# Last attention layer: value products of two steps issued together behind every even step

### What does this kernel compute?

```python
def _L3_conv_ref(x, w_proj, b_proj, w_out, b_out):
    NUM_HEADS = 8
    HEAD_DIM = 32
    SCALE = HEAD_DIM ** (-0.5)
    B, C, H, W = x.shape
    N = H * W
    tokens = x.reshape(B, C, N).transpose(0, 2, 1)
    qkv = (tokens @ w_proj + b_proj).reshape(B, N, NUM_HEADS, 3 * HEAD_DIM)
    q, k, v = jnp.split(qkv, 3, axis=-1)
    attn = jnp.einsum('bihd,bjhd->bijh', q, k) * SCALE
    attn = jax.nn.softmax(attn, axis=2)
    res = jnp.einsum('bijh,bjhd->bihd', attn, v).reshape(B, N, NUM_HEADS * HEAD_DIM)
    out = res @ w_out + b_out + tokens
    return out.transpose(0, 2, 1).reshape(B, C, H, W)
```

### What does the change do?

The value products of steps s-2 and s-1 both go behind the scores and maxima of an even step s, with the denominators directly behind them. An odd step then holds scores and score products for the maxima alone. The value products of step 30 move behind the loop, ahead of the first projection. No product, sum or buffer is added or dropped.

```diff
                 for c in maxima[HG:]:
                     row_max3(c)
-                if s:
+                if s and s % 2 == 0:
+                    weigh3(s - 2)
                     weigh3(s - 1)
                 for g in sums_at(s):
                     denominators(g)
                 if jt == ROWS_AT and n + 1 < BLK:
                     turn_max3(n + 1)
+            weigh3(STEPS3 - 2)
             project(0, 0, range(NG))
             denominators(len(SUMS) - 1)
```

### What did one profiled run look like?

The page is one execution under the profiler, slowest core; times in us unless marked ns, Lnnn a source line. Parts: engine busy times, 40 slices in busy tenths (PEclk is TensorE's granted clock), DMA queues, the critical chain, the costliest instruction groups (busy, mean ns, idle before and its releaser), DMA issues.

```text
span 345.4 us, 4860 instructions; the slowest of 8 cores (343.1 to 345.4 us)
## 1 busy us (share of the span) xinstructions
PE 332.0 (96%) x1883; PEld 232.6 (67%) x1883; DVE 237.5 (69%) x364; ACT 169.9 (49%) x313; POOL 142.2 (41%) x97
## 2 busy tenths in 40 slices
PE   8999999999999999998799999999999999999993
PEld 6888887889787878877599767745444454433341
DVE  2666789454956894635975389498777777728972
ACT  1442465310734653334874314566555476678920
POOL 0222556200015563001892625467656776760310
PEclk9999999999999999999999999999999999999999
DMA  6730000000000000000000034578000000000002
GB/s 206 265 87 1 2 0 3 0 0 2 0 2 0 2 2 0 0 2 0 0 2 3 0 99 114 129 174 200 21 0 2 0 1 2 0 4 0 0 32 91
DMA packets 7239, 12.49 MB, mean 36 GB/s; under 512 B 1616, under 2 KB 2832, under 8 KB 7216
## 3 DMA queue, kind: packets, MB, share of 16 engines
q1 hardware_dynamic: 6736, 11.64, 12.2%
q0 software_dynamic: 192, 0.39, 0.5%
q10 hardware_dynamic: 288, 0.15, 0.2%
HBM read 4.80 MB, written 1.05 MB: 17 GB/s over the span
## 4 chain that ended last, share of the span: by engine, by line
PE 80%; DVE 13%; ACT 4%; issue 1%; POOL 0%; ACTq 0%; DVEq 0%
PE banks L438 33%; PE banks L770 10%; PE banks L781 9%; PE banks L743 6%; PE banks L585 5%; PE banks L788 4%; PE banks L658 3%; DVE row_max L1277 2%; DVE full_max L1279 2%; DVE half_max L1381 2%; PE banks L704 2%; DVE turned L1285 2%; ACT probs L929 2%; PE banks L706 1%; DVE bias L1275 1%
## 5 line engine op out<-in xcount | busy, mean ns | idle before, releaser
L1381 DVE TENSOR_REDUCE half_max<-banks 128x1 f32<-128x512 f32 x96 | 59.4, 680 | 20.0 <-PE banks L743 20.0
L438 PE MATMUL banks<-turned,v_hi 128*128 128x512 f32 (+1 forms) x240 | 63.3, 353 | 0.0
L770 PE MATMUL banks<-turned 97*128 97x512 f32 x128 | 49.0, 424 | 0.3 <-ACT h L1036 0.3
L1094 POOL TENSOR_TENSOR rden<-den,neg_one 128x1 f32<-128x1 f32 x24 | 13.0, 540 | 81.6 <-ACT probs L929 81.6
L1096 POOL TENSOR_TENSOR probs<-probs,rden 128x1024 f32<-128x1024 f32 x24 | 45.4, 1894 | 1.9
L438 PEld LDWEIGHTS banks<-turned,v_hi 128*128 128x128 f32 x240 | 41.2, 189 | 5.8 <-issue 0.7
L770 PEld LDWEIGHTS banks<-turned 97*128 97x128 f32 x128 | 23.2, 188 | 28.6 <-issue 13.0
L438 PE MATMUL banks<-turned,v_lo 128*128 128x512 f32 (+1 forms) x120 | 41.7, 348 | 0.0
L929 ACT ACTIVATE probs<-banks,bias 128x1024 f32<-128x1024 f32 x24 | 26.8, 1118 | 29.2 <-DVE bias L1280 25.3
L743 PE MATMUL banks<-turned 96*128 96x512 f32 x96 | 39.6, 419 | 0.5 <-DVE half_max L1381 0.3
L1285 DVE TENSOR_TENSOR turned<-banks,turned 128x512 fp32r<-128x512 f32 x48 | 30.8, 682 | 12.4 <-ACT turned L935 12.4
(11 more groups left out here) (199 smaller groups left out, 637.5 us busy)
## 6 DMA issues: line engine op xcount, KB each, us to landing
turned<-u_lo SPq DMA_DIRECT2D x24, 64.0 KB, 2.0
turned<-v_lo SPq DMA_DIRECT2D x12, 128.0 KB, 2.3
turned<-v_hi SPq DMA_DIRECT2D x12, 128.0 KB, 2.3
turned<-u_hi SPq DMA_DIRECT2D x18, 64.0 KB, 2.0
xa<-in_x SPq DMA_DIRECT2D x2, 512.0 KB, 6.8
raw<-in_w SPq DMA_DIRECT2D x4, 256.0 KB, 5.4
raw<-in_w SPq DMA_DIRECT2D x2, 512.0 KB, 6.7
out<-xa SPq DMA_DIRECT2D x4, 256.0 KB, 2.7
```

The source lines that it names most:

```text
L438: ins = mm(dst, lhs[i], rhs[j], start=first and n == 0, stop=last and n == 2)
L770: mm(dst, stacks[g][1][0:ST + 1, jt // TCH, hd, tile(jt % TCH)], stacks[g][0][0:ST + 1, ch, hd, :], start=True, stop=True).then_inc(ring3_ ...
L1381: nc.vector.tensor_reduce(half_max[:, n % 2, m // NCH, m % NCH:m % NCH + 1], max_bank(c), AX_X, ALU.max).then_inc(max3_done, 1)
```

### What were the times without the change?

| what | value |
|---|---|
| median of 3 runs | 347.02 us (346.86 to 347.09) |
| profiled execution, its time | 347.27 us |
| profiled execution, span of the slowest core | 345.4 us |
| TensorE busy | 332.0 us (96%) |
| VectorE busy | 237.5 us (69%) |
| ScalarE busy | 169.9 us (49%) |
| GpSimd busy | 142.2 us (41%) |
| share of TensorE in the chain that ended last | 80% |

### Did it help?

Change in run time: +3.0%.

The kernel became slower: 358.57 us (median of 4 runs, 357.27 to 358.73) against 347.05 us (of 4 runs too), a ratio of 1.0301 (95% interval 1.0264 to 1.0337), 11.5 us.

A forecast was written before the change was run, and what follows sets the result against it. The prediction took TensorE's gapless order in the last layer to set the pace. Losses at maxima (2.5 and 1.5 us), score banks (4 us) and additions (1 us) summed to 9 us: 356 us, range 350.5 to 361 us.

The forecast's parts named there:

- The saving: Merged stretches spare one change between full products and 32-row products per pair: about 0.25 us, some 4 us in all.
- Maxima (steps 1 to 20): Steps with maxima: bursts wait for VectorE's reductions, 2.5 us over six pairs, plus about 1.5 us for inverting and joining.
- the wait of the tenth product for the seventh reduction: Bursts with 10 maxima, 3 banks: tenth product waits until 5.1 us; pair takes 8.4 us, 0.45 us longer than before.
- Pairs with 8 maxima: Pairs of steps whose burst holds 8 maxima: forecast to about break even.
- inverting and joining: Inverted denominators and joined maxima fall into a burst on VectorE: about 1.5 us, an estimate.
- Banks of the scores (steps 21 to 30): Steps without maxima: with 4 banks the eighth score waits for the fourth exponential, until 2.67 us; five pairs lose 4 us.
- a pair without denominators: Two steps without maxima: forecast at 5.05 us against 4.22 us, from the bank wait, 0.5 us and two value-product batches.
- Carrying additions: VectorE's additions wait for value products that come a step later, which holds up later exponentials: 1 us, an estimate.

### Why the direction was right and the sizes of its terms were not

The change made the kernel slower by 11.5 us (358.57 us against 347.05 us), where 9 us had been forecast. The main cause: two steps' scores and maxima now go out in one burst, and the PSUM banks hold too few of them. ScalarE and VectorE, which used to empty the banks during each step's value products, now let TensorE wait, above all in steps 21 to 30. The change made from step 21 on alone cost 8.1 us (355.41 us), made up to step 20 alone 3.4 us (350.76 us; 0.9 us of it lies where the two orders meet, outside the steps with maxima). With six banks in place of four for the late scores the whole change took 351.24 us, and with the additions on VectorE that carry one pair's sum to the next cut short as well 349.28 us.

- **The saving is there, and it is small.** The forecast put it at 0.25 us a pair of steps, for one change less between products of the full array and value products of 32 output rows. With both late waits away, the pair of steps 27 and 28 took 4.04 us against 4.26 us before: 0.22 us. (Steps 21 to 30 took 23.63 us against 24.78 us, but 0.73 of these 1.15 us lie in the pair 29-30, where the shortened addition also ends a wait that the kernel before has.) The Trainium skill, "TensorEngine Tiling (Array Packing)", Key Properties, says that changing the tiling mode drains TensorE. The trace fits this, though it shows a delay and not the drain: of the scores and maxima behind value products, the second starts 0.34 us behind the first, and the later ones 0.23 us apart.

- **Maxima (steps 1 to 20): mis-sized, too large.** The forecast took the wait of the tenth product for the seventh reduction as the limit, 8.4 us for a pair of steps with ten maxima; measured were 8.25 us against 7.93 us. Pairs with 8 maxima and no other work on VectorE broke even (7.06 against 6.98 us), as forecast. The pairs 11-12 and 13-14, in which denominators are inverted and maxima joined between the reductions, lost 0.86 and 0.46 us. In sum it is 2.6 us in steps 3 to 20 and 0.3 us in steps 1 and 2 of the trace, where 4 us had been set (1.5 us for inverting and joining, and 2.5 us for the rest, though six pairs at 0.45 us are 2.7 us). That the reductions set the pace is read from the traces: TensorE's weight loads for these products waited 11.2 us for them in the last layer, 3.9 us before. No run gave the maxima more banks.

- **Banks of the scores (steps 21 to 30).** Forecast were 5.05 us for a pair without denominators; measured were 5.03 us, and 4.04 to 4.17 us with six banks. Four us had been set for five such pairs. With the additions cut short, the five pairs took 6.11, 5.03, 5.89, 5.03 and 5.87 us, before the change 5.31, 4.24, 5.34, 4.26 and 5.63 us: 3.2 us more, as the pairs 25-26 and 29-30, with denominators, lose less. That is net of the saving. Two more banks on top brought these steps from 27.9 to 23.6 us, so the waits for banks held TensorE up by 4.3 us.

- **Carrying additions: mis-sized, too small.** The step that set 1 us, without a working, for VectorE's additions behind later value products failed in its size. They delay the exponentials of steps 25 and 29, which reuse the buffer that is read. Cutting them short brought the two pairs 25-26 and 29-30 from 6.98 and 6.99 us at the full clock to 5.89 and 5.87 us: 2.2 us.

- **The clock: no term for it.** The forecast had TensorE waiting, and priced only the waiting. In the profile TensorE stood idle for 1.18 us ahead of the scores of steps 26 and 30, got them released one by one, and the granted clock then fell to the lower of its two levels, 1.2 and 2.4 GHz: one step's value products took 1.71 us and not 0.88 us. With the change made from step 21 on alone, the same pair of steps took 6.98 us on a core whose clock held and 8.60 us on one where it fell, 1.6 us; with the whole change the slowest core has two such falls. With 16 products of no use put into the waits, the clock held in both pairs (6.99 us each) and the kernel took 355.19 us, 3.4 us less. The Trainium skill, "TensorE: Matmul & The Clock Gate", What's actually happening, says that a clock gate follows how busy the array has been. This run agrees: with the array kept busy the clock stayed up.

So 4 + 4 + 1 = 9 us had been set, and 2.9 + 3.2 + 2.2 + 3.4 = 11.7 us were found, by the traces and, for the clock, by the kernel's time; 11.5 us were measured. That the forecast of 356 us came within 2.6 us is partly luck: the maxima and the banks, set 1.9 us too high together, made up for part of the additions and the clock, 4.6 us too low.

### What carries over to other kernels?

Before products are grouped to spare changes of mode on TensorE, count what the burst in front of them asks of the engines that empty its banks: with b banks, the n-th product waits until the (n-b)-th has been read, and the readers start each burst from rest (here VectorE stood idle for 2.18 us ahead of one). Look also at who waits for the products that were moved back, since additions that wait for them cost 2.2 us here. Where TensorE is made to wait, add the price of its clock to that of the wait; if the wait can't be taken away, products of no use in it can pay for themselves, as they did here with 3.4 us.

### What did the hardware show beyond expectation?

An idle time of 1.18 us, followed by four scores about 0.5 us apart, was enough for the granted clock to fall: at the second such place (step 30) on all 8 cores of the profiled run, at the first (step 26) on one core alone, with the same instructions on each. With the change made from step 21 on alone, it fell at the first place on six of the 8 cores. Idle times of 0.70 to 0.93 us at the same places, with six banks for the scores and two scores 0.49 us apart behind them, left the clock at its upper level on all 8 cores of that profile, and so did the four slow scores without the long idle time, with the additions cut short. Why the first place differs from core to core stays open. So does what brings the clock down in the kernel before: in four of 16 executions one core had a mean granted clock of 0.99 and a span some 3 us above the others', and no trace of these is kept.
